# Column and row picks of the first stage made in twos and a slot earlier

**Profile.** How to read it: one execution, slowest core, us unless ns; L and a number is a source line. 1 busy time by engine, 2 the same in 40 slices (tenths; PEclk the granted TensorE clock), 3 DMA queues, 4 the chain that set the end, 5 groups by cost and what they waited for, 6 DMA issues and landing times. The chain is left out here.

```text
span 3537.9 us, 56214 instructions
## 1 busy us (share of the span) xinstructions
PE 3382.1 (96%) x14230; PEld 2619.8 (74%) x14230; DVE 2839.0 (80%) x4921; ACT 2338.5 (66%) x14070; POOL 1810.3 (51%) x2379
## 2 busy tenths in 40 slices
PE   7999998999998999999999999999999999689999
PEld 5666665666565788878788888888888888578888
DVE  5565555655544899999999999999999999568897
ACT  1111111211122799989999999999999999688997
POOL 3212111211112565766656666566666665678886
PEclk9999999999999999999999999999999999899999
DMA  7766566666658767567665676657756656587775
GB/s 266 282 230 230 209 232 243 242 214 231 247 186 226 188 157 176 126 145 173 158 151 131 158 181 161 160 134 163 181 134 167 139 133 169 172 306 248 253 257 198
DMA packets 345402, 685.80 MB, mean 194 GB/s; under 512 B 38990, under 2 KB 252856, under 8 KB 323512
## 3 DMA queue, kind: packets, MB, share of 16 engines
q1 hardware_dynamic: 289088, 594.50, 58.1%
q0 software_dynamic: 21504, 53.31, 4.8%
q10 hardware_dynamic: 34480, 34.34, 2.9%
HBM read 444.01 MB, written 256.18 MB: 198 GB/s over the span
## 5 line engine op out<-in xcount | busy, mean ns | idle before, releaser
L1233 ACT ACTIVATE junk<-psum_a 128x128 f32<-128x128 f32 x6144 | 1606.7, 292 | 200.7 <-PE psum_a L1137 134.3
L1233 ACT ACTIVATION_READ_ACCUMULATOR junk<-psum_a 128x1 f32 x6144 | 1365.6, 223 | 0.0
L1178 DVE TENSOR_REDUCE group_sum<-psum_d 128x56 f32<-128x896 f32 x1024 | 1111.3, 1085 | 85.5 <-PE psum_d L1137 46.0
L1137 PE MATMUL psum_d<-v_t,pk 128*128 128x512 f32 x1920 | 754.2, 393 | 0.0
L1285 POOL DMA_INDIRECT sum_dram<-total,idx_all x512 | 505.9, 988 | 228.2 <-POOL total L1296 124.1
L989 POOL TENSOR_TENSOR own<-whole 128x256 f32<-128x256 f32 x128 | 113.0, 883 | 867.2 <-DVE own_mixed L787 533.6
L745 ACT COPY whole<-ring 128x256 f32<-128x256 f32 x128 | 47.6, 372 | 721.7 <-PE ring L660 721.7
L1136 PE MATMUL psum_d<-u_t,pk 128*128 128x512 f32 x1280 | 504.5, 394 | 6.8 <-issue 5.7
L688 PE MATMUL wide<-shared,h 128*128 128x512 f32 x1024 | 493.8, 596 | 0.0
L1137 PE MATMUL psum_a<-v_t,pk 128*128 128x512 f32 x1152 | 453.7, 394 | 0.0
L1597 ACT ACTIVATE masked<-masked,of_u,half_sign 128x128 f32<-128x128 f32 x1024 | 399.8, 481 | 61.6 <-POOL masked L1534 61.6
(11 more groups left out here) (225 smaller groups left out, 5576.9 us busy)
## 6 DMA issues: line engine op xcount, KB each, us to landing
rows_dram<-split SPq DMA_DIRECT2D x128, 512.0 KB, 3.2
sum_dram<-zero SPq DMA_DIRECT2D x128, 512.0 KB, 4.0
u_t<-rows_dram SPq DMA_DIRECT2D x64, 1024.0 KB
shared<-sum_dram SPq DMA_DIRECT2D x64, 1024.0 KB, 5.7
first_u<-rows_dram SPq DMA_DIRECT2D x62, 1024.0 KB
pk<-pick_dram SPq DMA_DIRECT2D x448, 128.0 KB, 2.7
whole_dram<-whole SPq DMA_DIRECT2D x128, 256.0 KB, 3.4
pick_dram<-first_v SPq DMA_DIRECT2D x128, 256.0 KB, 3.4
```

What stands on the lines that cost most here:

```text
L1137: return nc.tensor.matmul(dst, pk[n % PKS][:, SLOTS + at:SLOTS + at + P], part(v_t[n % VG][:], b, LB), start=False, stop=True)
L1178: nc.vector.tensor_reduce(out_[:, :, 1:EG], in_[:, :, GW:LATE].rearrange("p b (g k) -> p b g k", k=GW), AX, ALU.add, apply_absolute_value= ...
L1233: last = nc.scalar.activation(junk[:, a % RING_A, k * LATE:(k + 1) * LATE], psum_a[a % RING_A][:, k * LATE:(k + 1) * LATE], ACT.Abs, accum ...
```

**Timings so far.**

| What | Value |
|---|---|
| Time, median of 3 (lowest to highest) | 3538.75 us (3537.7 to 3539.83) |
| Profiled execution: own time, span | 3539.98 us, 3537.9 us |
| Busy share of the span: PE, DVE, ACT, POOL | 96%, 80%, 66%, 51% |
| TensorE busy in 440 to 640 us | 183.85 of 200 us |
| Granted TensorE clock in 440 to 640 us | 1.00 |
| DMA share in 440 to 640 us | 0.67 |
| Store of a pick (pick_dram), issue to landing, median | 3.4 us |
| Starts of the L660 groups of two unhindered slots | 517.93 us, 523.57 us |

**Task.**

```python
# x: (16, 1024, 256); adj: (1024, 1024), symmetric support, about 6% nonzero
pre_u = einsum('bud,dk->buk', x, W1[:256])
pre_v = einsum('bvd,dk->bvk', x, W1[256:])
hidden = relu(pre_u[:, :, None, :] + pre_v[:, None, :, :] + b1)
S = sigmoid(einsum('buvk,ko->buvo', hidden, W2)[..., 0] + b2[0])
a_t = einsum('buv,bud->bvd', S * adj, x)
m_t = einsum('uv,bud->bvd', adj, x) * x
z = beta1 * x + beta2 * (a_t @ Wa + ba) + beta3 * (m_t @ Wm + bm)
```

**Modification.** Each VectorE slot makes the first half of two row picks at its start and the second half at its end, with the wait for the buffer moved to the second half. TensorE ranks these two in the next slot, side by side in one PSUM bank; VectorE then makes both column picks with one operation near the end of that slot, and TensorE places the two in the slot after, ahead of the next two ranks. SyncE issues a slot's pick stores ahead of its row stores.

```diff
--- before.py
+++ after.py
@@ -554,10 +554,10 @@
                                 sp.dma_start(places[q * VB:(q + 1) * VB, :].bitcast(fp32),
                                              pick_dram[block_of(0, 0), :, :]).then_inc(pick_loaded[0], 16)
                         for t in range(NT):
-                            store_rows(b, t)
                             for q in (2 * t - 2, 2 * t - 1):
                                 if 0 <= q < len(pairs):
                                     store_pick(pairs[q])
+                            store_rows(b, t)
                             if b == B - 1:
                                 row_landed((b if t == NT - 1 else b - 1) * NT)
                                 load_first(t)
@@ -600,14 +600,15 @@
                             if between:
                                 between(c)
 
-                    def rank_pair(p_):
-                        t, j = divmod(p_, NJ)
-                        unit = unit_of[p_]
-                        pe.wait_ge(cells_ready, 2 * (t + 1))
-                        pe.wait_ge(u_picked, p_ + 1)
-                        waits(pe, v_picked, unit)
-                        nc.tensor.matmul(rankp[:, 0:SLOTS], cells[t % 2][:, j, :], pick[p_ % RPK][:, 0:SLOTS],
-                                         start=True, stop=True).then_inc(ranked, 1)
+                    def rank_pairs(p_):
+
+                        pe.wait_ge(u_picked, p_ + 2)
+                        waits(pe, v_picked, unit_of[p_])
+                        for i in range(2):
+                            t, j = divmod(p_ + i, NJ)
+                            pe.wait_ge(cells_ready, 2 * (t + 1))
+                            nc.tensor.matmul(rankp[:, i * SLOTS:(i + 1) * SLOTS], cells[t % 2][:, j, :], pick[(p_ + i) % RPK][:, 0:SLOTS],
+                                             start=True, stop=True, skip_group_check=True).then_inc(ranked, 1)
 
                     def index_pair(p_):
                         k, r = divmod(p_, PAIRS // 2)
@@ -691,12 +692,13 @@
                                                         start=(t == 0), stop=(t == NT - 1))
                                 if i % (2 * NT) == 2 * NT - 1:
                                     last.then_inc(msg_psum, 1)
-                                if i == 9:
+                                if i == 8:
                                     waits(pe, start_taken, starts_before(b + 1))
-                                if i % 2 == 1 and lo + (i - 5) // 2 in pairs:
-                                    rank_pair(lo + (i - 5) // 2)
-                                if i % 2 == 0 and lo + (i - 6) // 2 - 2 in pairs:
-                                    index_pair(lo + (i - 6) // 2 - 2)
+                                if i % 4 == 0 and lo + 2 * (s - 2) in pairs:
+                                    for p_ in (lo + 2 * (s - 2), lo + 2 * (s - 2) + 1):
+                                        index_pair(p_)
+                                if i % 4 == 1 and lo + 2 * (s - 1) in pairs:
+                                    rank_pairs(lo + 2 * (s - 1))
                         for i in range(HT):
                             waits(pe, ring_free[i % 2], USES * b + NT + i // 2)
                             for t in (2 * i, 2 * i + 1):
@@ -801,19 +803,24 @@
 
                     def start_pick(p_):
                         t, j = divmod(p_, NJ)
-                        waits(dve, pick_stored[p_ % RPK], 16 * (p_ // RPK))
-                        waits(dve, placed, p_ - RPK + 1)
+                        waits(dve, u_picked, p_ - 1)
                         TS(started[p_ % 2][:], slot_row[:], row_start[:, t, j:j + 1], None, ALU.is_ge).then_inc(u_part, 1)
 
                     def pick_u(p_):
                         t, j = divmod(p_, NJ)
                         dve.wait_ge(u_part, p_ + 1)
+                        waits(dve, pick_stored[p_ % RPK], 16 * (p_ // RPK))
+                        waits(dve, placed, p_ - RPK + 1)
                         STT(out=pick[p_ % RPK][:, 0:SLOTS], in0=slot_row[:], scalar=row_end[:, t, j:j + 1],
                             in1=started[p_ % 2][:], op0=ALU.is_lt, op1=ALU.mult).then_inc(u_picked, 1)
 
                     def pick_v(p_):
-                        dve.wait_ge(ranked, unit_of[p_] + 1)
-                        TT(pick[p_ % RPK][:, SLOTS:2 * SLOTS], rankp[:, 0:SLOTS], slot_next[:], ALU.is_equal).then_inc(v_picked, 1)
+
+                        at = p_ % RPK * 2 * SLOTS
+                        dve.wait_ge(ranked, unit_of[p_ + 1] + 1)
+                        TT(first_v[:, at:at + 4 * SLOTS].rearrange("p (a h k) -> p a h k", a=2, h=2)[:, :, 1, :],
+                           rankp[:, 0:2 * SLOTS].rearrange("p (a k) -> p a k", a=2),
+                           slot_next[:].rearrange("p (a k) -> p a k", a=1).broadcast_to([P, 2, SLOTS]), ALU.is_equal).then_inc(v_picked, 2)
 
                     def take_acc(p_):
                         k = p_ // (PAIRS // 2)
@@ -866,6 +873,7 @@
                     starts_taken = [0]
                     for b in range(B):
                         pairs = pairs_of(b)
+                        lo = pairs.start
                         left, second, first = tile_at(b), tile_at(b + 1), tile_at(b + 2)
                         for s in range(NT):
                             g = b * NT + s
@@ -877,17 +885,9 @@
                                 low(b, s - 1)
                             if s >= 2:
                                 take_own(b, s - 2)
-                            for q in (2 * s - 1, 2 * s):
-                                if 0 <= q < len(pairs):
-                                    p_ = pairs[q]
-                                    start_pick(p_)
-                                    if q:
-                                        pick_v(p_ - 1)
-                                    if p_ == PAIRS // 2 + 3:
-                                        take_acc(PAIRS // 2 - 1)
-                                    pick_u(p_)
-                                elif q == len(pairs) and q:
-                                    pick_v(pairs[q - 1])
+                            for q in (2 * s, 2 * s + 1):
+                                if q < len(pairs):
+                                    start_pick(pairs[q])
                             if s == 0:
                                 if second is not None:
                                     dve.wait_ge(summed, second + 1)
@@ -932,6 +932,13 @@
                                         op0=ALU.mult, op1=ALU.add).then_inc(scaled, 1)
                                 if len(pairs):
                                     take_acc(pairs.stop - 1)
+                            if 2 <= 2 * s <= len(pairs):
+                                pick_v(pairs[2 * s - 2])
+                            if lo + 2 * (s - 2) + 1 == PAIRS // 2 - 1 and s >= 2:
+                                take_acc(PAIRS // 2 - 1)
+                            for q in (2 * s, 2 * s + 1):
+                                if q < len(pairs):
+                                    pick_u(pairs[q])
                             if b == B - 1 and 1 <= s <= 4:
                                 indices(s - 1)
                         message(b, 1)
```

**Estimate beforehand.** The prediction took TensorE to set the first stage's pace, stalled by late row picks. From 3538.75 us it took 77 for stalls, added 6 given back and took 2 for the clock: about 3466, stated as 3468 us, range 3450 to 3494.

**Outcome.** Change in run time: -2.6%.

The changed kernel takes 3448.08 us (median; 3446.24 to 3450.98) against 3539.29 us for the kernel before in the same runs: 91.2 us less, a ratio of 0.9743 with a 95% interval of 0.9726 to 0.976.

A forecast was written before the change was run, and what follows sets the result against it.

The forecast's parts named there:

- The chain of waits: First stage: TensorE sets the pace, waiting 61.3 us for row picks, late because VectorE waits 130.8 us for stores.
- What removes it: Row picks ranked a slot later: stores get about 5.6 us against 3.4 us median landing, plus 2 to 3 us slack.
- The worth of the stalls: TensorE's rank waits for row picks: 61.3 us booked plus some 0.23 us for each of 66, about 77 us gained.
- The clock: Granted clock fell to 0.83 in a stretch with stalls; fewer stalls may give back a few us, 2 counted.
- Time given back: Where VectorE also makes a later tile's ranks, next slot's index matmuls may wait for column picks: 6 us lost.

**Why the direction was right and the size was not.**

**Cause.** The kernel lost its time because a pick buffer was used again before its store had landed. SyncE's program had a slot's row stores ahead of the pick stores, and the trace shows them going out in that order: in one slot of the kernel before, a pick was ready at 516.71 us, the rows went out at 520.92 us and the pick's store at 522.16 us. It landed only after VectorE had come to the row pick that takes over its buffer, which stood 4.86 us. In sum VectorE stood 130.8 us for such stores in 38 waits, and TensorE behind it. With nothing changed but those two calls swapped the kernel took 3451.01 us, 0.9745 of the time of the kernel before in the same runs (3541.88 us), where the whole change gave 0.9743; with a fifth buffer and the old order it took 3453.48 us. The rest of the change (picks made in twos, the shared bank, the merged column pick, picks a slot ahead) adds 2 to 3 us to the swap (the 13 batches with picks took 822.89 us with the swap alone and 820.68 us with all), which the total times can't tell from nothing.

**The chain of waits: right.** The prediction said that TensorE sets the pace, that its one large wait is for row picks, and that those are late through stores. The two waits vanish together: with the swap alone VectorE's for stores fell from 130.8 to 4.2 us and TensorE's for row picks from 61.3 to 1.6 us, and in the changed kernel both are gone but for 0.2 us.

**What removes it: half right.** The prediction led with picks ranked a slot later, gave the stores a slot of 5.6 us for a landing of 3.4 us, and had a slack of 2 to 3 us take whatever is still late; it did not say which of these is needed. The changed kernel does show 3.1 us of slack. But with the stores in their old order it took 3468.51 us, 20.4 us more: the slack alone hides most of the lateness and still leaves TensorE 27 late pairs of ranks, which cost 19 us (12.4 us of them are booked as idle). The earlier stores alone suffice; the slack alone doesn't. The two remedies overlap, so their gains don't add. By their ratios they are 90 us for the swap alone (0.0255 of 3539 us) and 73 us for the rest alone (0.0205 of 3539 us).

**The worth of the stalls: nearly right.** The prediction added 0.23 us to each of 66 booked waits and came to 77 us. Idle time was indeed understated: between the kernel before and the one with the two calls swapped, 69 ranks started earlier by 77.1 us in sum, where the booked waits for row picks and cells differ by 60.8 us, so some 0.24 us more for each. (The 2.81 and 0.24 us that the prediction used are idle times before a weight load and not times from start to start; their difference is the same.) TensorE's small waits for cells (1.1 us in 6) and for an accumulator (1.2 us in one) went too, with the same addition some 4 us by estimate; they weren't counted.

**The clock: mis-sized, the largest miss.** The prediction saw the granted clock fall to 0.83 in one stretch of 10 us with stalls, which alone lost 1.7 us, and counted 2 us for all. This is the term of the sum that failed: it measured 12 us. Over all batches with picks the clock fell seven times, each time behind a stalled rank and for some 3 to 4 us, to the lower of its two levels (1.2 of 2.4 GHz). That makes some 24 us at half the clock, so 12.0 us lost, and against the kernel with the swap alone the matmuls of these stretches are late by 11.7 us. One of the falls, in the kernel before (busy us by stretch; clock, DMA share and GB/s at the end of the line):

```profile
188.00:190.00 2.00, 1.12 (x6) 1.05 (x7) 1.50 (x5) 0.00 (x0) 0.76 (x2) 1.00 0.78 261
190.00:194.00 4.00, 4.00 (x10) 2.41 (x9) 3.52 (x7) 0.99 (x2) 0.35 (x1) 0.57 0.87 325
```

TensorE was busy 1.12 of 2 us, and then worked without a pause at 0.57 of the clock in the mean. The changed kernel and the three others (its stores in the old order, the swap alone, five buffers) had no such fall between 140 us and the end of their picks. The Trainium skill, in "TensorE: Matmul & The Clock Gate", section "HAM oscillation — how this bites in real kernels", describes a kernel whose matmuls start at the slow clock after each wait for a DMA; the trace agrees in part, as here such waits reach TensorE by way of VectorE and a fall came behind seven of them and not behind each of the 66.

**Time given back: didn't come.** The prediction took off 6 us for index matmuls that wait for column picks behind VectorE's long operations. The trace after has no such wait: in one of its slots column picks were ready 2.9 us before their index matmuls, and no weight load of an index matmul stood idle for longer than an unhindered one (0.24 us). Only with the stores in their old order did 14 index matmuls come late, by 1.7 us in sum. VectorE, no longer standing for stores, runs ahead.

The sum as it came out: 61.3 us booked, 15 us not booked, 12 us clock, about 4 us other waits: 92 us, against the 92.2 us measured in these batches. The 15 and the 4 are estimates with 0.23 us to each wait, so that the sum closes this well is partly luck. The prediction's was 77 + 2 - 6 = 73 us, taken as 71 in the forecast: 10 us short in the clock, 6 us in the give-back and 4 us in waits left out. The chain of waits was right; the forecast missed through the size of these terms, the clock's above all.

**What to carry to other kernels.**

When an engine waits for a store before it reuses a buffer, look first at when that store was issued and what stood ahead of it in its queue's program, and compare with the moment its data were ready; here the store went out 5.45 us behind its data, and with two calls swapped 1.05 us. Another buffer does the same where memory allows. And count what a stall does to the clock over the whole stage: sum the granted clock in short stretches, since one sampled stretch says nothing of how often it falls.

**What the runs showed of the hardware.**

The lower clock didn't need a long pause: the longest booked wait of TensorE for a row pick was 2.3 us, and yet the clock fell seven times. With the change's picks a slot ahead and the stores in the old order, booked waits of up to 1.8 us were left, and the clock never fell in these batches. Which pattern of waits brings it down wasn't tried.

A stalled rank costs about 0.23 us more than its booked idle: 2.25 us where 2.02 us is booked in one of them, and 77.1 us where 60.8 us is booked over 69. The Trainium skill says in "Perfetto Trace Analysis", section "Tensor Engine Instruction (MATMUL, LD_WEIGHTS)", that the ends of matmuls are estimated by a model. No run here shows the true ends; the trace shows the same rank with 0.36 us after a stall and 0.68 us without one, so such a length is not the time of the work alone.

A store of 256 KB took 2.0 to 5.7 us from issue to landing with the order alone changed (median 3.6 us), and its issue 0.7 us in the median. In this program the buffer is held for all of that, from the issue on.
